# Routed experts in blocks of 256 slots, with every expert's weights split ahead in the shared stage

**Trace summary.** One profiled execution on the slowest core, in us unless ns is written; L12 is line 12 of the kernel. 1 busy time (PEld: TensorE's weight loads), 2 busy tenths in 40 slices (PEclk: granted clock), 3 DMA queues, 4 the chain that ended last, 5 costly groups with the idle time before them and its releaser, 6 DMA issues. The chain is left out here.

```text
span 2260.9 us, 29211 instructions
## 1 busy us (share of the span) xinstructions
PE 1705.2 (75%) x8484; PEld 1380.8 (61%) x8484; DVE 1728.1 (76%) x3152; ACT 1073.1 (47%) x1705; POOL 625.6 (28%) x455
## 2 busy tenths in 40 slices
PE   0046666435999699999999999927998489993876
PEld 0035555434888588888888888823454377883765
DVE  8948999654777578888888888846999477766787
ACT  0017665212333255555555555526887355542554
POOL 0204434104700213344433334320000133311553
PEclk9987776557999799999999999968999699996998
DMA  4320000111020334445544444340000100001001
GB/s 132 111 87 1 0 0 0 51 40 38 1 39 19 112 106 121 127 121 135 126 125 123 120 129 119 89 112 1 0 0 0 42 1 0 0 0 39 19 19 38
DMA packets 88122, 132.45 MB, mean 59 GB/s; under 512 B 26224, under 2 KB 67696, under 8 KB 86912
## 3 DMA queue, kind: packets, MB, share of 16 engines
q1 hardware_dynamic: 68352, 107.57, 15.4%
q0 software_dynamic: 19712, 24.20, 6.0%
HBM read 101.78 MB, written 30.04 MB: 58 GB/s over the span
## 5 line engine op out<-in xcount | busy, mean ns | idle before, releaser
L100 PE MATMUL p_r<-xs_hi,w_hi_r 128*128 128x512 f32 x736 | 295.5, 401 | 28.4 <-DVE g_r L1181 25.4
L102 PE MATMUL p_r<-xs_hi,w_lo_r 128*128 128x512 f32 x736 | 291.8, 396 | 0.0
L101 PE MATMUL p_r<-xs_lo,w_hi_r 128*128 128x512 f32 x736 | 291.3, 396 | 0.0
L1397 POOL DMA_INDIRECT h_acc<-y_out,slot_token x92 | 145.1, 1577 | 437.9 <-ACT y_out L1462 416.9
L100 PEld LDWEIGHTS p_r<-xs_hi,w_hi_r 128*128 128x128 f32 x736 | 139.4, 189 | 61.6 <-DVE g_r L1181 28.1
L1720 PE MATMUL p_j<-xa,wm_f 128*128 128x512 f32 (+1 forms) x384 | 169.8, 600 | 0.9 <-ACT gate L1804 0.9
L1389 POOL DMA_INDIRECT x_in<-token_rows,slot_token x92 | 113.2, 1230 | 180.3 <-POOLq L1204 150.1
L102 PEld LDWEIGHTS p_r<-xs_hi,w_lo_r 128*128 128x128 f32 x736 | 139.1, 189 | 32.4
L101 PEld LDWEIGHTS p_r<-xs_lo,w_hi_r 128*128 128x128 f32 x736 | 139.6, 190 | 28.7
L1157 ACT ACTIVATE lin_r<-p_r,b 128x512 f32<-128x512 f32 x184 | 124.5, 677 | 45.9 <-PE p_r L102 41.4
L1166 ACT ACTIVATE sg_r<-g_r 128x512 f32<-128x512 f32 x92 | 58.2, 633 | 182.9 <-DVE g_r L1183 182.9
(11 more groups left out here) (390 smaller groups left out, 5210.0 us busy)
## 6 DMA issues: line engine op xcount, KB each, us to landing
w_raw<-in_w SPq DMA_DIRECT2D x115, 512.0 KB, 3.6
h<-in_x SPq DMA_DIRECT2D x4, 1024.0 KB, 7.9
h_rows<-h SPq DMA_DIRECT2D x4, 1024.0 KB, 3.9
h<-h_rows SPq DMA_DIRECT2D x4, 1024.0 KB, 5.1
token_rows<-xn_rows SPq DMA_DIRECT2D x8, 512.0 KB, 3.0
h_acc<-h SPq DMA_DIRECT2D x8, 512.0 KB, 2.9
h<-h_acc SPq DMA_DIRECT2D x8, 512.0 KB, 8.7
out_h<-h SPq DMA_DIRECT2D x8, 512.0 KB, 2.9
```

What stands on the lines that cost most here:

```text
L100: pe.matmul(out, w_hi, m_hi, start=(first and k == 0), stop=False)
L101: pe.matmul(out, w_hi, m_lo, start=False, stop=False)
L102: mm = pe.matmul(out, w_lo, m_hi, start=False, stop=(last and k == n - 1))
L1397: pool.indirect_dma_start(scratch["h_acc"], bass.IndirectOffsetOnAxis(ap=route.token[:, BT * n + t, 0:1], axis=0), y_out[:, n % 2, t], Non ...
```

**Timings so far.**

| | before |
|---|---|
| median of three runs | 2261.88 us |
| profiled execution's own time | 2262.76 us |
| its span | 2260.9 us |
| TensorE (PE) busy | 1705.2 us, 75% |
| VectorE (DVE) busy | 1728.1 us, 76% |
| ScalarE (ACT) busy | 1073.1 us, 47% |
| GpSimd (POOL) busy | 625.6 us, 28% |

**Computes.**

```python
scores = softmax(xt @ gate_w.T)
_, idx = top_k(scores + gate_b, 2)
comb = (take_along_axis(scores, idx)[..., None] * one_hot(idx, 8)).sum(1)

def body(acc, p):
    ew1, eb1, ew3, eb3, ew2, eb2, ce = p      # 256x1024, 256x1024, 512x256
    h = swiglu((xt @ ew1 + eb1) * (xt @ ew3 + eb3))
    return (acc + ce[:, None] * (h @ ew2 + eb2), None)
routed, _ = scan(body, zeros_like(xt), (w1, b1, w3, b3, w2, b2, comb.T))
shared = swiglu((xt @ sw1 + sb1) * (xt @ sw3 + sb3)) @ sw2 + sb2
return routed + shared
```

**Patch.** Blocks have 256 slots, and there are 39 of them. During the shared stage, one chunk beside each of its 32 tiles, all eight experts' weights are loaded, split by ScalarE and VectorE and stored to memory as pairs of high part and remainder. The routed stage loads these pairs into one of two weight buffers. Even turns go through the first half of the list of blocks and odd turns through the second half (`listed`), each half with its own buffer, and a load is carried out only where `fresh` says that the expert differs from that of the block before in the list. A half of two tiles' worth of columns (2 x 256) takes the place of one tile's 512, gathers and results have rings of three, and the loops of the routed stage are unrolled.

```diff
-NRB = TOPK * NT // BT + E - 1
+RT = 2
+RB = RT * P
+NRB = (TOPK * B * S - E) // RB + E
+NFIT = (B * S + RB - 1) // RB
+NEVEN = (NRB + 1) // 2
+CW = KT * 4 * P + D
+
+
+def listed(n):
+
+    return n // 2 + NEVEN * (n % 2)
...
+                chain(dve.tensor_tensor(fresh_f[:, 1:NRB], expert_f[:, 1:NRB], expert_f[:, 0:NRB - 1], ALU.is_gt))
+                chain(dve.memset(fresh_f[:, 0:1], 1.0))
+                chain(dve.memset(fresh_f[:, NEVEN:NEVEN + 1], 1.0))
+                chain(dve.tensor_copy(route.fresh[:, :], fresh_f[:, :]))
...
+        chunk = ctx.enter_context(nc.sbuf_tensor("chunk", [P, 2, 2, CW], F32))
+        W = CW - D
...
+                def load_chunk(k):
+                    e, j = k // NJ, k % NJ
+                    if k >= 2:
+                        sp.wait_ge(s_cst[k % 2], 32 * (k // 2))
+                    sp.dma_start(chunk[:, k % 2, 1, 0:W], a["w13"][k * P:(k + 1) * P, :]).then_inc(s_raw[k % 2], 16)
+                    sp.dma_start(chunk[:, k % 2, 1, W:CW], a["w2"][e * P:(e + 1) * P, j * D:(j + 1) * D]).then_inc(s_raw[k % 2], 16)
+
+                def store_chunk(k):
+                    e, j = k // NJ, k % NJ
+                    rows = slice(e * P, (e + 1) * P)
+                    sp.wait_ge(s_clo, k + 1)
+                    sp.dma_start(scratch["w13_split"][rows, 2 * W * j:2 * W * (j + 1)].rearrange("p (v c) -> p v c", v=2),
+                                 chunk[:, k % 2, :, 0:W]).then_inc(s_cst[k % 2], 16)
+                    sp.dma_start(scratch["w2_split"][rows, 2 * D * j:2 * D * (j + 1)].rearrange("p (v c) -> p v c", v=2),
+                                 chunk[:, k % 2, :, W:CW]).then_inc(s_cst[k % 2], 16)
+
+                def store_rows(i):
+                    sp.dma_start(scratch["h_acc"][i * BLK:(i + 1) * BLK, :].rearrange("(t p) d -> p t d", p=P), chip.h[:, BT * i:BT * (i + 1)]).then_inc(s_h0, 16)
+
+                load_chunk(0)
+                load_chunk(1)
+                for k in range(NC):
+                    store_chunk(k)
+                    if k + 2 < NC:
+                        load_chunk(k + 2)
+                    if k % NJ == NJ - 2 and k >= NJ:
+                        store_rows(k // NJ - 1)
+                    if k == 5 * NJ:
+                        sp.wait_ge(s_sent, 16 * TOPK * NT)
+                        sp.dma_start(route.token[:], scratch["slots"].rearrange("(n p) v -> p n v", p=P)).then_inc(s_tab, 16)
+                store_rows(NB - 1)
+                for r in range(2):
+                    sp.wait_ge(s_cst[r], 32 * (NC // 2))
...
+                        act.wait_ge(s_raw[j % 2], 32 * (NJ // 2 * i + j // 2 + 1))
+                        act.activation(chunk[:, j % 2, 0].bitcast(F32R), chunk[:, j % 2, 1], ACT.Copy).then_inc(s_chi, 1)
...
+                        dve.wait_ge(s_chi, NJ * i + j + 1)
+                        dve.tensor_tensor(chunk[:, j % 2, 1].bitcast(F32R), chunk[:, j % 2, 1], chunk[:, j % 2, 0], ALU.subtract).then_inc(s_clo, 1)
...
+                def load_w13(n, t):
+                    e = sp.value_load(route.expert[0:1, listed(n):listed(n) + 1], min_val=0, max_val=E - 1)
+                    fresh = sp.value_load(route.fresh[0:1, listed(n):listed(n) + 1], min_val=0, max_val=1)
+                    if n >= 2:
+                        sp.wait_ge(s_ph, 2 * NT2 * (n - 2) + 2 * t + 2)
+                    sp.dma_start(w13[n % 2][:, 2 * t:2 * t + 2].rearrange("p j v k c -> p (j v k c)"),
+                                 scratch["w13_split"][ds(e * P, P), 4 * W * t:4 * W * (t + 1)], cond=fresh).then_inc(s_w13[n % 2][t], 16)
...
+                    sp.dma_start(w2[n % 2][:].rearrange("p j v d -> p (j v d)"), scratch["w2_split"][ds(e * P, P), :], cond=fresh).then_inc(s_w2[n % 2], 16)
...
+                def half(n, i, parity, t, hf, first):
+                    if not (first and t == 0):
+                        pe.wait_ge(s_st, 2 * (2 * NT2 * n + 2 * t + hf - 1))
+                    for c in range(2):
+                        for q, out in ((2 * hf, p1[hf]), (2 * hf + 1, p3[hf])):
+                            w = w13[parity][:, 2 * t + c].bitcast(F32R)
+                            mm = split_matmuls(pe, out[:, c], [(w[:, 0, k, q * P:(q + 1) * P], w[:, 1, k, q * P:(q + 1) * P]) for k in range(KT)],
+                                               [(x_hi[:, parity, k], x_lo[:, parity, k]) for k in range(KT)])
+                    mm.then_inc(s_ph, 1)
+
+                def down(n, i, parity, t, first=False):
+                    pe.wait_ge(s_hl, NT2 * n + t + 1)
+                    if t == 0:
+                        pe.wait_ge(s_w2[parity], 16 * (i + 1))
+                        if not first:
+                            pe.wait_ge(s_out, RT * (n - 1))
+                    for j in range(2 * t, 2 * t + 2):
+                        w = w2[parity][:, j].bitcast(F32R)
+                        for r in range(RT):
+                            hi, lo = hid_hi[:, j, r * P:(r + 1) * P], hid_lo[:, j, r * P:(r + 1) * P]
+
+                            pe.matmul(p_y[parity][:, r], hi, w[:, 0], start=(j == 0 and r == 0), stop=False, skip_group_check=True)
+                            pe.matmul(p_y[parity][:, r], hi, w[:, 1], start=False, stop=False, skip_group_check=True)
+                            mm = pe.matmul(p_y[parity][:, r], lo, w[:, 0], start=False, stop=(j == NJ - 1), skip_group_check=True)
+                    mm.then_inc(s_dn[t], 1)
...
+                    for t in range(NT2):
+                        k = NT2 * n + t
+                        if not (first and t == 0):
+                            dve.wait_ge(s_gl, k)
+                        for c in range(2):
+                            dve.wait_ge(s_lin, 4 * k + c + 1)
+                            dve.scalar_tensor_tensor(out=g[:, c], in0=p3[0][:, c], scalar=bias(t, c, 1), in1=lin[:, 0, c], op0=ALU.add, op1=ALU.mult).then_inc(s_st, 1)
+                        dve.wait_ge(s_st, 4 * k + 2)
+                        dve.tensor_scalar(g[:], g[:], SWIGLU_LIMIT, None, ALU.min).then_inc(s_gm, 1)
+                        if t:
+                            low(n, t - 1)
+                        elif not first:
+                            low(n - 1, NT2 - 1)
+                        for c in range(2):
+                            dve.wait_ge(s_lin, 4 * k + 2 + c + 1)
+                            dve.scalar_tensor_tensor(out=li[:, c], in0=p3[1][:, c], scalar=bias(t, c, 3), in1=lin[:, 1, c], op0=ALU.add, op1=ALU.mult).then_inc(s_st, 1)
+                        dve.wait_ge(s_st, 4 * k + 4)
+                        dve.tensor_scalar(li[:], li[:], SWIGLU_LIMIT, -SWIGLU_LIMIT, ALU.min, ALU.max).then_inc(s_lc, 1)
+                        dve.wait_ge(s_lc, k + 1)
+                        dve.wait_ge(s_gm, k + 1)
+                        dve.scalar_tensor_tensor(out=gl[:], in0=li[:], scalar=1.0, in1=g[:], op0=ALU.add, op1=ALU.mult).then_inc(s_gl, 1)
+                        dve.wait_ge(s_gl, k + 1)
+                        dve.wait_ge(s_sg, k + 1)
+                        dve.tensor_tensor(hid[:, t], gl[:], sg[:], ALU.mult).then_inc(s_hm, 1)
```

More of the change, by code:

```diff
@@ L1215, in shared_expert_stage @@
         s_h0 = sem("shared_sum_stored")
+        s_raw = [sem(f"chunk_loaded{r}") for r in range(2)]
+        s_chi = sem("chunk_hi_ready")
+        s_clo = sem("chunk_lo_ready")
+        s_cst = [sem(f"chunk_stored{r}") for r in range(2)]
+        NC = E * NJ
         with nc.sbuf_tensor("raw_s", [P, KT * 4 * P], F32) as raw, nc.Block() as block:
@@ L1338, in routed_experts_stage @@
[L1338 to L1342, removed]
+        x_in = sb("x_in", [P, RING, RT, D])
+        x_hi = sb("xs_hi", [P, 2, KT, RB], F32R)
+        x_lo = sb("xs_lo", [P, 2, KT, RB], F32R)
+        lin = sb("lin_r", [P, 2, 2, RB])
+        g = sb("g_r", [P, 2, RB])
+        li = sb("li_r", [P, 2, RB])
+        sg = sb("sg_r", [P, 2, RB])
@@ new lines, in routed_experts_stage @@
+        gl = sb("gl_r", [P, 2, RB])
+        hid = sb("hid_r", [P, 2, 2, RB])
+        hid_hi = sb("hid_hi_r", [P, NJ, RB], F32R)
+        hid_lo = sb("hid_lo_r", [P, NJ, RB], F32R)
+        y_out = sb("y_out", [P, RING, RT, D])
+        p1 = [ps(f"p1_r{h}", [P, 2, RB]) for h in range(2)]
+        p3 = [ps(f"p3_r{h}", [P, 2, RB]) for h in range(2)]
+        p_y = [ps(f"p_y_r{r}", [P, RT, D]) for r in range(2)]
+        p_t = ps("p_t_r", [P, KT, RB])
+        weight = route.token[:].bitcast(F32)
@@ L1345, in routed_experts_stage @@
         s_xl = sem("slots_lo_ready")
-        s_y = sem("y_added")
+        s_ph = sem("halves_projected_r")
+        s_lin = sem("lin_ready_r")
+        s_st = sem("halves_multiplied_r")
+        s_gm = sem("g_limited_r")
+        s_lc = sem("l_limited_r")
+        s_gl = sem("gl_ready_r")
+        s_sg = sem("sigmoid_ready_r")
+        s_hm = sem("hidden_ready_r")
+        s_hh = sem("hidden_hi_ready_r")
+        s_hl = sem("hidden_lo_ready_r")
+        s_dn = [sem(f"w2_applied{t}_r") for t in range(NT2)]
+        s_out = sem("y_taken_r")
```

(148 more changed lines are left out.)

180 lines of the change are left out of this document (71 added, 109 removed).

**Outcome.** The edit saved 2.6% of the run time.

| | before | after |
|---|---|---|
| median | 2262.81 us (4 runs) | 2205.76 us (4 runs, 2202.56 to 2207.33) |
| profiled execution's own time | 2262.76 us | 2205.89 us |
| its span | 2260.9 us | 2204.1 us |
| first to last projection of the shared stage | 533.6 to 757.0 us, 223.4 | 536.0 to 830.1 us, 294.1 |
| first transposes to last result write of the routed stage | 781.2 to 1495.7 us, 714.5 | 854.1 to 1441.2 us, 587.1 |

The ratio is 0.9744, 95% interval 0.9727 to 0.9761. The shared stage grew by 70.7 us and the routed stage shrank by 127.4, which is the change of the spans, 56.8; what is left elsewhere, up to 2.4 us either way, cancels.

The account below looks back on a forecast made before the run. TensorE was taken to bound the routed stage and be fully busy in the shared one. 106 us less routed, about 20 more shared and a few at its end: about 85 less, 2,176 us, range 2,140 to 2,212.

Parts of the forecast that it names:

- a gain of 106 us in the routed stage: Routed stage: 23 blocks taking 691 us become 39 taking about 585 us, all of the gain on TensorE.
- a loss of some 20 us in the shared stage: Shared stage: about 20 us more, from the wait for chunks stored and loaded beside the tiles.
- A few us for the last store at the shared stage's end: End of the shared stage: a few us more while the last store lands.
- Fewer slots: Routed stage: 9,984 slots in place of 11,776 give the 106 us, with 256-column matmuls as efficient on TensorE.
- The sum for a new block: Routed stage: 96 and 24 matmuls at 0.12 us and four transposes, about 14.7 us of TensorE.
- the loss that the sum put on each of the 39 blocks: Routed stage: the old block's loss (29.5 to 30.0 us) kept in the new, making 14.7 us 15.0.
- Taking the splits out buys nothing directly: Routed stage: removing five splits a block, 1.2 us of VectorE each, saves no time directly.
- A changed expert's load fits: Routed stage: a changed expert's 4 MB has over a block's time to land.
- The price in the shared stage: Shared stage: added chunk work, with VectorE reaching 6.8 us beside TensorE's 7.05 a tile; about 20 us more.
- the ring of two chunks: Shared stage: store, load, copy, VectorE's turn and subtraction make 14 to 15 us against two tiles' 14.1.
- The way to the other side: Shared stage: 1.9 MB a tile doesn't fit, tiles up to 11 us, 125 us more, near 2,280; slower: 0.04.

**Why the prediction was right, with both of its terms too small.**

**Direction and time.** The prediction was 2,176 us, between 2,140 and 2,212, and the kernel takes 2205.76. Its two parts were a gain of 106 us in the routed stage and a loss of some 20 us in the shared stage. They measured 127.4 and 70.7, and the kernel gained 57 us where 85 were forecast. Both terms were too small, and as the one is a gain and the other a loss, the errors partly cancelled: with the gain as forecast and the loss as measured, the time would have been 2,227 us, outside the range. That it came out inside, near the upper end, was luck in this respect. A few us for the last store at the shared stage's end, also forecast, didn't show: from the last projection to the routed stage's first transpose it is 24.0 us, and 24.2 before.

**Fewer slots: right.** The main cause of the gain is that 39 blocks of 256 slots are 9,984 slots where 23 blocks of 512 were 11,776. TensorE is the limit there, and a matmul of 256 columns follows the last by 0.12 us, half of the 0.235 of 512 columns. Against the kernel before with its repeated splits taken out, which runs TensorE without gaps as the changed kernel does, the routed stage is 97.6 us shorter (684.7 to 587.1). The sum for a new block, 14.7 us, follows from half of 0.235; with the rounded 0.12 that it names, 120 matmuls and four transposes are 15.0. The block took 14.6. Of the 21.4 us by which the gain was missed, 14 are the loss that the sum put on each of the 39 blocks (15.0 us) and that they don't have, and 7 lie at the stage's two ends, which the sum left out (23.5 us before, 16 after).

**"Taking the splits out buys nothing directly": wrong.** The prediction saw VectorE busy 83.59 of 100 us and TensorE 96.30, and took the missing 3.7% for a loss that any block has. It was the splits. The kernel before, changed so that the routed stage loads and splits only its first block's weights, took 2234.77 us against 2264.59, its routed stage was 29.8 us shorter, and TensorE went to 100.00 of 100 us. TensorE had waited 25.4 us in 21 waits for VectorE's products, late behind splits of 1.22 us each. (The loads and ScalarE's copies were left out as well; the waits name VectorE.) An engine with time left on average still makes the limiting engine wait if a long piece of other work stands in its queue just where its result is due.

**A changed expert's load fits: right, and the condition isn't needed.** The prediction gave a changed expert's load over a block's time to land, and took it as 4 MB; it is 5.24. With all 39 blocks loading it the kernel took 2208.68 us, at 402 GB/s and with TensorE busy as before. So neither the condition nor the order of the blocks that makes changes rare is seen to be part of the gain.

**The price in the shared stage: right cause, wrong size.** The prediction named the ring of two chunks: store, load, copy, turn and subtraction in 14 to 15 us against two tiles' 14.1. Without the indirect writes of the slot list beside it, it is little more than that: with these writes put behind the stage, the projections took 247.7 us, 7.7 a tile and 15.5 for two. So the stage of 223.4 us grows by 24.3 for work and ring together, where about 20 was said. With a third buffer, and indirect reads in the place of the writes, it took 229.4: most of the 24.3 is the ring of two, and the added work costs 6.0 at most. The way to the other side that the prediction named, traffic that doesn't fit and 11 us a tile, had its symptom beside the indirect writes, where successive chunks, one a tile, are loaded 13 to 17 us apart, but not its cause, as the same traffic takes 7.7 us a tile without them.

**The term that was left out.** The other 46.4 us (294.1 against 247.7) are the main cause of the missed size: the prediction put the indirect writes beside the stores at nothing. For the first 90 us of the stage GpSimd writes the slot list to memory in 64 indirect transfers of 128 entries. In the kernel before only SyncE waited for memory in that time, 90.9 us for these very writes, and no other engine waited for that. TensorE stayed busy beside them, as this stretch of the kernel before shows (the third entry is TensorE, the seventh GpSimd), and so no row of that profile showed a price:

```profile
557.00:600.00 43.00, 43.00 (x222) 36.31 (x220) 28.81 (x50) 15.32 (x25) 33.55 (x32) 1.00 0.03 1
```

The change puts stores beside these writes and a ring that waits for each store. Beside the indirect writes a 1 MB store landed in 10.7 us, and 5.9 with as many indirect reads in their place; with the reads the kernel took 2165.85 us instead of 2205.76. SyncE's timeline in the kernel after shows the ring at work, and its DMA issues from 549 to 553 us how long the two stores of the first chunk took to land:

```profile
549.10 0.40 SPq L1285 DMA_DIRECT2D w_split<-chunk  x1
549.55 0.47 SPq L1287 DMA_DIRECT2D w_split<-chunk  x1
561.42 0.35 SPq L1278 DMA_DIRECT2D chunk<-in_w  x1
561.81 1.07 SPq L1279 DMA_DIRECT2D chunk<-in_w  x1
562.92 0.43 SPq L1285 DMA_DIRECT2D w_split<-chunk  x1
```

```profile
w_split<-chunk SPq DMA_DIRECT2D x1, 1024.0 KB, 7.8
w_split<-chunk SPq DMA_DIRECT2D x1, 256.0 KB, 11.9
```

The chunk's stores are issued at 549.10 (1 MB) and 549.55 us (256 KB), and the load that waits for both at 561.42: it is the small one that holds it. The second chunk's store, ready since VectorE's subtraction of 554.06 to 555.5 us, stands behind that load until 562.92. And the stretches of the same kernel (DMA share and GB/s are the last two entries) show that for much of the wait nothing moves:

```profile
553.00:557.00 4.00, 4.00 (x25) 3.50 (x24) 3.93 (x6) 1.53 (x3) 3.17 (x3) 1.00 0.78 163
557.00:561.00 4.00, 4.00 (x19) 3.22 (x19) 2.83 (x5) 0.91 (x2) 3.11 (x3) 1.00 0.06 3
```

From 557 to 561 us the DMA engines are busy 6% and carry 3 GB/s, and the 256 KB store is still not told as landed. The Trainium skill, page "DMA: Bandwidth & Descriptors", section "Queues, rings and completion order", states that a transfer's semaphore increment is a strongly ordered write, which lands only after every earlier write from that DMA engine, across its queues. By that, a store waits for the small writes of GpSimd's queue that went before on the same DMA engine; the idle stretch, and the 10.7 us with writes against 5.9 with reads, agree with it. That the increments themselves were held is inferred and not seen, as the trace has no record of a write's receipt.

**What a wait costs TensorE beyond its length.** Here are the shared stage's projections and the work beside them as one stretch, first of the kernel before and then of the kernel after (TensorE is the third entry, its granted clock the third from the end):

```profile
533.60:757.50 223.90, 223.90 (x1115) 188.16 (x1116) 154.60 (x275) 80.13 (x127) 67.30 (x64) 0.99 0.10 17
```

```profile
536.00:830.30 294.30, 242.07 (x1114) 199.77 (x1115) 196.02 (x304) 115.05 (x157) 69.43 (x64) 0.90 0.73 215
```

TensorE is idle for 52.2 us of the second, and its 1,114 matmuls took 18.2 us more than as many before, at a mean granted clock of 0.90 instead of 0.99. After a wait of 9.37 us its matmuls of 512 columns started 0.43 us apart, at a granted clock of 0.50 (the lower of its two levels), and from 578.8 us on 0.24 apart again:

```profile
573.55 0.79 PE L110 MATMUL p_s<-x_hi,w_hi_s 128*128 x1 [9.37 <-DVE g_s L1197]
...
574.56 0.63 PE L112 MATMUL p_s<-x_hi,w_lo_s 128*128 x1
574.99 0.63 PE L110 MATMUL p_s<-x_hi,w_hi_s 128*128 x1
...
579.03 0.40 PE L111 MATMUL p_s<-x_lo,w_hi_s 128*128 x1
579.27 0.40 PE L112 MATMUL p_s<-x_hi,w_lo_s 128*128 x1
```

So about a quarter of the stage's growth is slower matmuls; with three buffers and indirect reads, where the waits are nearly gone, as many matmuls took 225.4 us. The prediction had no term for them.

**What beats both.** A third buffer, with each load waiting for a store that is a tile older, brings the changed kernel to 2172.93 us, and with 24 of the 64 indirect writes moved ahead of the stage to 2167.90 (ratio to the kernel before 0.9558). With three buffers the indirect writes still cost some 24 us: with reads in their place the stage took 229.4 us instead of 253.5, and the kernel 2140.38. Whether the list can be made without writing it to memory wasn't tried.

**What to carry to other kernels.**

Before stores are put into a stage, look at who else writes to memory there, and not only at bytes and engines' idle shares: a transfer that costs nothing in a stage where nobody waits for memory can nearly double the landing time of a store that somebody does wait for (5.9 to 10.7 us here). A ring that must wait for landings wants one buffer more than the sum of undisturbed times asks for (worth 33 us here), and the waiting load should rather not stand ahead of a store that is ready, though that order wasn't tried by itself. And a few per cent of gaps on the limiting engine should be read in its waits before they are carried over as a loss that every version has.

**What the runs showed of the hardware that was not expected.**

- Indirect writes of 8-byte entries held up unrelated stores (1 MB: 10.7 us instead of 5.9), while indirect reads of the same entries did not. Sending them over 220 us instead of 88 shortened each delay (8.2 us) and made the stage longer, 2228.2 us in all, as more stores had them beside them.
- TensorE kept its pace, 847 matmuls in 100 us, beside transfers at 402 GB/s into the buffers next to those it read.
- The page's line of bytes read from HBM is the same, 267.31 MB, whether 9 or 39 of the conditional loads were carried out; the queue's line (159.59 and 316.88 MB) tells them apart.
